# Edge lists and the sort of a graph kernel cut into pieces and moved between VectorE's bias additions; loads and first gathers reordered

**Profiler page.** How to read it: one execution, slowest core, us unless ns; L and a number is a source line. 1 busy time by engine, 2 the same in 40 slices (tenths; PEclk the granted TensorE clock), 3 DMA queues, 4 the chain that set the end, 5 groups by cost and what they waited for, 6 DMA issues and landing times.

```text
span 4306.7 us, 50378 instructions
## 1 busy us (share of the span) xinstructions
PE 3045.1 (71%) x9533; PEld 2025.7 (47%) x9533; DVE 1327.5 (31%) x2475; ACT 520.0 (12%) x941; POOL 2948.6 (68%) x3115
## 2 busy tenths in 40 slices
PE   8998876766667676677766666666666666666669
PEld 3344654444444444444444444444444444444447
DVE  6664332222221222222223323333232323333232
ACT  3342100000000000000000111111111110111110
POOL 2036777777777777777777777777777777777740
PEclk9999998888887888888887878897788887888889
DMA  8357444444444444444443333333333333333336
GB/s 224 127 193 211 131 144 137 146 132 141 146 141 131 146 141 134 134 136 136 127 143 111 114 112 113 114 113 113 114 114 112 114 114 111 114 114 114 112 90 172
DMA packets 255940, 568.86 MB, mean 132 GB/s; under 512 B 101653, under 2 KB 130965, under 8 KB 243414
## 3 DMA queue, kind: packets, MB, share of 16 engines
q0 software_dynamic: 147936, 404.16, 32.8%
q1 hardware_dynamic: 100722, 156.25, 10.7%
q10 hardware_dynamic: 7044, 6.40, 0.4%
HBM read 444.27 MB, written 122.30 MB: 132 GB/s over the span
## 4 chain that ended last, share of the span: by engine, by line
POOL 43%; PE 24%; issue 18%; DMA 6%; SPq 5%; DVE 4%; POOLq 0%; DVEq 0%; ACT 0%; ACTq 0%
POOL messages L613 43%; PE ps_q L1333 11%; PE ps_sum L1421 9%; DMA messages<-table,rows_now 6%; SPq L413 3%; PE ps_q L1618 2%; SPq L409 1%; PE ps_q L1466 1%; DVE rows_now L1037 1%; DVE h_block L1112 0%; DVE h_block L1118 0%; DVE carry L1120 0%; DMA messages<-table,edge_row 0%; PE ps_tr L1319 0%; DMA carried<-table 0%
## 5 line engine op out<-in xcount | busy, mean ns | idle before, releaser
L613 POOL DMA_INDIRECT messages<-table,rows_now x2954 | 2802.4, 949 | 909.0 <-issue 869.5
L1421 PE MATMUL ps_sum<-messages,onehot 128*128 128x256 f32 x6036 | 1922.0, 476 | 1143.4 <-DMA messages<-table,rows_now 1082.4
L1421 PEld LDWEIGHTS ps_sum<-messages,onehot 128*128 128x128 f32 x6036 | 1368.0, 236 | 1665.3 <-DMA messages<-table,rows_now 1170.3
L1333 PE MATMUL ps_q<-w_rel,x_t 128*128 128x512 f32 x1568 | 701.1, 600 | 0.6 <-ACT x_t L725 0.6
L1333 PEld LDWEIGHTS ps_q<-w_rel,x_t 128*128 128x128 f32 x1568 | 301.6, 195 | 340.9 <-issue 335.0
L916 DVE TENSOR_TENSOR table_out<-ps_q,bias 128x512 f32<-128x512 f32 x392 | 266.3, 690 | 626.8 <-PE ps_q L1333 623.0
L1038 DVE TENSOR_TENSOR onehot<-ps_tr,edge_col 128x2048 f32<-128x2048 f32 x196 | 449.1, 2291 | 0.0
L1112 DVE TENSOR_TENSOR h_block<-ps_sum,carry 128x256 f32<-128x256 f32 x98 | 41.6, 425 | 1315.3 <-PE ps_sum L1421 1315.3
L740 ACT ACTIVATE table_out<-table_out 128x512 f32<-128x512 f32 x392 | 246.3, 628 | 653.5 <-DVE table_out L916 653.5
L1118 DVE TENSOR_TENSOR h_block<-h_block,ps_sum 64x256 f32<-64x256 f32 x98 | 41.6, 424 | 752.3 <-PE ps_sum L1421 752.3
L725 ACT ACTIVATE x_t<-ps_x 128x192 f32<-128x192 f32 x97 | 27.0, 278 | 1233.6 <-PE ps_x L1319 1233.6
(11 more groups left out here) (186 smaller groups left out, 1226.3 us busy)
## 6 DMA issues: line engine op xcount, KB each, us to landing
table<-table_out SPq DMA_DIRECT2D x96, 1024.0 KB, 4.4
carried<-table SPq DMA_DIRECT2D x5632, 1.0 KB
messages<-table,rows_now POOLq DMA_INDIRECT x2954, 2.8
w_rel<-slice_weights_t SPq DMA_DIRECT2D x50, 256.0 KB, 3.7
slice_weights_t<-weights_t SPq DMA_DIRECT2D x49, 256.0 KB, 2.3
res<-in_x SPq DMA_DIRECT2D x12, 512.0 KB, 4.0
out<-table_out ACTq DMA_DIRECT2D x48, 128.0 KB, 3.3
res<-in_x SPq DMA_DIRECT2D x3, 1536.0 KB, 9.7
```

The source lines that it names most:

```text
L613: pool.indirect_dma_start(out=target, out_offset=None, in_=table, in_offset=bass.IndirectOffsetOnAxis(ap=rows, axis=0)).then_inc(semaphore ...
L1333: last = mm(ps_q[c][:, :], x_t[:, slot, k * P:(k + 1) * P], w_rel[:, k, c * bank:(c + 1) * bank], start=(k == 0), stop=(k == 1))
L1421: last = mm(ps_sum[h][:, 0:dim], onehot[:, h, t, :], source, start=(t == 0), stop=(t == tiles[-1]))
```

**Timings so far.**

- median of 3 runs: 4308.47 us
- lowest, highest: 4306.70, 4312.96 us
- profiled execution, device time: 4308.48 us
- its span, first to last instruction: 4306.7 us
- mean granted TensorE clock: 0.854
- busy: PE, DVE, ACT, POOL: 3045.1, 1327.5, 520.0, 2948.6 us

**Computes.**

```python
def rgcn_layer(x, W, b, src, dst, edge_type, num_nodes):
    xt = jnp.einsum('ni,rio->rno', x, W)
    msg = jax.nn.relu(xt[edge_type, src] + b)
    return jax.ops.segment_sum(msg, dst, num_segments=num_nodes)

x = x + two rgcn_layers(layernorm(x))      # W0, b0, then W1, b1
x = x + slice_attention(layernorm(x))      # 8 heads, 64 slices; W_fx, W_x, W_slice, W_q, W_k, W_v, W_out
```

**Modification.**

- GpSimd's six operations on the edge lists go. VectorE makes the row numbers in three pieces with one fused multiply-add each, the shifted targets and the window columns in two each, and the largest and smallest column of each half with four reductions.
- These and the sort, 29 pieces in all, are handed to `table1_block` three at a time for blocks 12 to 21; `add_bias` runs one ahead of each of its additions 2, 3 and 4. `s_sorted` is raised ahead of the comparison that makes the flag.
- SP issues the small loads one by one behind the stores of blocks 9 to 24, and `bias0` ahead of W0.
- Iteration 1's gathers are written out and read their rows from `edge_row`, so they wait for `s_used` and no more for `s_rows`.

```diff
+            sp.dma_start(bias0[:, :], b0.unsqueeze(0).to_broadcast([P, dim])).then_inc(s_bias0, 16)
             load_w(w0, s_w0)
-            sp.dma_start(bias0[:, :], b0.unsqueeze(0).to_broadcast([P, dim])).then_inc(s_bias0, 16)
...
             sp.wait_ge(s_diag_zero, 1)
+            for n in range(9, 9 + len(small)):
+                store_table(n, n, n % 2, table1)
+                sp.dma_start(*small[n - 9]).then_inc(s_small, 16)
+            for n in range(22, 22 + len(late)):
+                store_table(n, n, n % 2, table1)
+                sp.dma_start(*late[n - 22]).then_inc(s_late, 16)
+            store_table(25, 25, 1, table1)
+            with sp.Fori(13, tab_blocks // 2) as i:
...
-            step(pool.tensor_scalar(edge_row[:, real], edge_row[:, real], rels, None, ALU.mult))
-            step(pool.tensor_tensor(edge_row[:, real], edge_row[:, real], typ_i[:, real], ALU.add))
-            step(pool.tensor_scalar(edge_dst[:, real], dst_i[:, real], float(OFFSET), None, ALU.add))
...
-            step(pool.tensor_scalar(distance, edge_col[:, real], (P - 1) / 2, None, ALU.subtract))
-            step(pool.tensor_tensor(distance, distance, distance, ALU.mult))
...
             with pool.If(general == 0):
-                with pool.Fori(1, staged + 1) as i:
+                for h in range(HALVES):
+                    for t in range(QUAD, TILES):
+                        if t % QUAD == 0:
+                            pool.wait_ge(s_used[h * half_quads + t // QUAD], 2)
+                        column = slots + h * TILES + t
+                        gather_rows(messages[:, h * TILES + t, :], table1, edge_row[:, column:column + 1],
+                                    s_gathered[h * half_quads + t // QUAD])
+                with pool.Fori(2, staged + 1) as i:
                     gather_iteration(table1, i, first_quad=1)
...
-            def add_bias(n, slot, bias, stores):
+            def add_bias(n, slot, bias, stores, beside=()):
...
                 for c in range(banks):
+                    if 0 < c <= len(beside):
+                        beside[c - 1]()
                     dve.wait_ge(s_tab_mm[c], n + 1)
...
+            def table_rows_of_edges(part):
+                if part == 0:
+                    dve.wait_ge(s_edges, 16 * 12)
+                some = slice(part * edges_here // 3, (part + 1) * edges_here // 3)
+                step(vec.scalar_tensor_tensor(edge_row[:, some], edge_row[:, some], float(rels), typ_i[:, some],
+                                              ALU.mult, ALU.add))
...
+            work = (*(in_turn(table_rows_of_edges, part) for part in range(3)),
+                    *(in_turn(shifted_targets, part) for part in range(2)),
+                    *(in_turn(columns_in_window, part) for part in range(2)),
+                    *(in_turn(extreme_column, part, op) for op in (ALU.max, ALU.min) for part in range(2)),
+                    find_furthest, clip_columns, make_keys,
+                    *(in_turn(compare, buffers[n % 2], buffers[1 - n % 2], *layer) for n, layer in enumerate(layers)),
+                    split_rows, split_columns, wrap_first_iteration, bound_early_rows, flag_bounded_rows)
+            first_block, by_block = 12, banks - 1
...
+            for n in range(10, 24):
+                done = max(0, n - first_block) * by_block
+                table1_block(n, n % 2, n // 2, work[done:done + by_block] if n >= first_block else ())
```

More of the change, by code:

```diff
@@ L230, in build_program @@
         spare = onehot[:, :, :, :].rearrange("p a t c -> p (a t c)")
-        distance = spare[:, 0:groups * TILES]
         sort_a, sort_b = (spare[:, 1600 + n * sorted_edges:1600 + (n + 1) * sorted_edges] for n in range(2))
+        extremes = spare[:, 2600:2604]
         beyond = spare[:, 2400:2400 + early_tiles]
@@ L957, in find_furthest, with extreme_column @@
+            def extreme_column(part, op):
+                some = slice(part * edges_here // 2, (part + 1) * edges_here // 2)
+                column = part + (0 if op == ALU.max else 2)
+                step(vec.tensor_reduce(extremes[:, column:column + 1], edge_col[:, some], AX_X, op))
             def find_furthest():
-                dve.wait_ge(s_lists, 1)
-                step(vec.tensor_reduce(furthest[:, :], distance, AX_X, ALU.max))
-            def make_keys():
+                step(vec.tensor_scalar(extremes, extremes, (P - 1) / 2, None, ALU.subtract))
+                step(vec.tensor_scalar(extremes[:, 2:4], extremes[:, 2:4], -1.0, None, ALU.mult))
+                step(vec.tensor_reduce(furthest[:, 0:1], extremes, AX_X, ALU.max))
@@ L986, in split_keys, with split_columns, wrap_first_iteration @@
+            def split_columns():
+                step(vec.tensor_scalar(whole, keys, P - 1, None, ALU.bitwise_and))
                 step(vec.tensor_copy(edge_col[:, in_order], whole))
+            def wrap_first_iteration():
                 vec.tensor_copy(edge_row[:, iters * slots:(iters + 1) * slots], edge_row[:, 0:slots])
                 step(vec.tensor_copy(edge_col[:, iters * slots:(iters + 1) * slots], edge_col[:, 0:slots]))
-            def bound_early_rows():
-                dve.wait_ge(s_bounds, ranks)
-                parts = ((0, sorted_groups, range(QUAD)),
-                         (sorted_groups * QUAD, HALVES, range(QUAD, ranks)))
-                views = []
-                for first, count, t in parts:
-                    width = count * len(t)
-                    by_group = [tile[:, first:first + width].rearrange("p (t g) -> p g t", g=count)
-                                for tile in (early_row, beyond)]
-                    rows = edge_row[:, 0:count * TILES].rearrange("p (g t) -> p g t", t=TILES)[:, :, t.start:t.stop]
-                    bound = row_bound[:, t.start:t.stop].unsqueeze(1).to_broadcast([P, count, len(t)])
-                    last = vec.tensor_tensor(by_group[0], rows, bound, ALU.min)
-                    views.append((by_group, rows))
@@ new lines, in _ @@
+            early_views = []
+            for first, count, t in ((0, sorted_groups, range(QUAD)),
+                                    (sorted_groups * QUAD, HALVES, range(QUAD, ranks))):
+                width = count * len(t)
+                early_views.append((
+                    *(tile[:, first:first + width].rearrange("p (t g) -> p g t", g=count)
+                      for tile in (early_row, beyond)),
+                    edge_row[:, 0:count * TILES].rearrange("p (g t) -> p g t", t=TILES)[:, :, t.start:t.stop],
+                    row_bound[:, t.start:t.stop].unsqueeze(1).to_broadcast([P, count, len(t)])))
@@ L1004, in bound_early_rows, with flag_bounded_rows @@
+            def bound_early_rows():
+                for kept, _, rows, bound in early_views:
+                    last = vec.tensor_tensor(kept, rows, bound, ALU.min)
                 step(last)
-                for (kept, differs), rows in views:
+                dve.sem_inc(s_sorted, 1)
+                for kept, differs, rows, _ in early_views:
                     last = vec.tensor_tensor(differs, rows, kept, ALU.not_equal)
                 step(last)
+            def flag_bounded_rows():
@@ L1024, in _, with in_turn @@
[L1024 to L1027, removed]
-            with step.loop(tab_blocks // 2 - 14, 2 * LN_STEPS) as i:
+            def in_turn(work, *arguments):
+                return lambda: work(*arguments)
+            buffers = (sort_a, sort_b)
+            layers = [(length, apart) for length in (2, 4, 8, 16) for apart in (8, 4, 2, 1) if 2 * apart <= length]
+            work = (*(in_turn(table_rows_of_edges, part) for part in range(3)),
[5 more added lines that the diff above has]
+                    split_rows, split_columns, wrap_first_iteration, bound_early_rows, flag_bounded_rows)
```

83 lines of the change are left out of this document (37 added, 46 removed).

**Estimate beforehand.** TensorE bounds the kernel up to about 390 us, GpSimd's gathers from 444 us on. 4308.48 - 13.69 - 12.38 + 0.95 - 0.50 + 0 = 4282.9, so 4283 us; range 4279 to 4288, with rivals 4276 to 4293.

**Effect.** Change in run time: -0.64%.

The changed kernel takes 4279.48 us, the median of four runs (4276.8 to 4281.79), beside 4307.59 of the kernel before (4305.56 to 4312.96). The ratio is 0.9936, with a 95% interval from 0.9921 to 0.9951: faster, by 28 us, where 25.5 were forecast. The profiled execution takes 4278.78 us with a span of 4277.0.

What follows compares the result with a forecast made beforehand.

Steps and rivals of the forecast that it cites:

- The first stage: TensorE filling table 1, up to about 390 us: first gather some 25.6 us ahead of 273.03.
- Lists off GpSimd: Three blocks at 81 to 116 us: without GpSimd's six operations, slowdown and cold clock go, -13.69 us.
- Pieces in the gaps: Blocks 12 to 21: sorting between additions saves 12.38 us, and comes back 0.95 late (bounds 0 to 1.8).
- The start: Bias load ahead of the weights: TensorE's 0.50 us wait for block 2's norm goes, -0.5 (bounds -0.5 to +0.5).
- Small loads and the new wait for the edges: SP's loads behind single stores, and VectorE's wait for edge loads in block 12: both cost 0.
- Rows in place: Iteration 1's gathers start up to 5.8 us earlier, but win 0 (bounds -5.8 and +5.8).
- the chain: Iteration 2's gathers hang on the folded bias behind iteration 0's last quad, not on iteration 1's gathers; nothing won.
- (c): Rival: gaps in blocks 12 to 21 aren't free, 21.1 us of pieces delay the norm; 4303.0 us, 7 in 100.
- (d): Rival: TensorE's clock falls in blocks 12 to 21, some 6.9 us a block; 4351 us, 3 in 100.
- (a): Rival: reading iteration 1's rows in place pays too, iteration 2 5.8 us sooner; 4277.1 us, 8 in 100.
- (b): Rival: the moved gathers hold back iteration 0's last quad on full DMA engines; 4288.7 us, 8 in 100.
- distance: From the first gather to iteration 2's first: 171.2 us, forecast wrong if it changes by over 2 us.

Runs made afterwards that it cites:

- e2: Changed kernel with GpSimd's six edge-list operations back and the sorting pieces starting in block 16; 4300.86 us, one run.
- e11: Changed kernel with W1's loads and the 4-byte column held behind iteration 0's last gathers, pieces spread so no gap is overfull; 4274.96 us, median.
- e5: Changed kernel with the bias load behind the weight loads again; 4284.34 us, one run.
- e6: Changed kernel with all sixteen small loads bunched behind block 9's store as before; 4276.72 us, one run.
- e1: Changed kernel with iteration 1's gathers again waiting for VectorE's copy of the rows; 4280.32 us, median.
- e8: Changed kernel with the 4-byte column stored behind block 25's store and iteration 1's rows copied again; 4282.29 us, median.
- e12: The changed kernel itself, unaltered, run again on the same chip beside the last version; 4279.98 us, median.
- e10: Changed kernel with the column in six pieces behind stores 25 to 30 and W1's loads held until iteration 0's last gathers landed; 4285.45 us, median.
- e3: Changed kernel with the same 29 pieces, three a block, behind the fourth addition and not in the gaps; 4314.92 us, one run.
- e4: Changed kernel with two pieces in each gap, so all of them in blocks 12 to 16; 4288.14 us, one run.
- e7: Changed kernel with the 4-byte column stored early, behind block 25's store and not behind W1's loads; 4281.60 us, median.

**Why the prediction was right.**

**The first stage: right, 26.24 us sooner where some 25.6 were forecast.**

- *Lists off GpSimd.* Forecast -13.69, measured 34.99 to 21.56, which is -13.43: the 0.26 over 3 x 7.10 is one block of 7.35 us. e2 brings the whole stretch back by GpSimd's operations alone.
- *Pieces in the gaps.* Forecast 0.95 us late, measured 1.44. The two overfull blocks came as worked out: from first addition to first addition, block 14 takes 7.78 us (0.68 late, forecast 0.71) and block 15 7.36 (0.26, forecast 0.29). The prices per element held: 0.69 to 0.70 for 0.71, 0.56 for 0.58, 0.96 and 0.97 for 0.97. What the sum lacked is 0.06 to 0.08 us in every other block with three pieces. In such a block the transposes start, as in one without, 0.14 to 0.18 us after the norm's write ends, so the norm has no slack left for any delay; what delays it is not shown, and e11 has the same without overfull gaps.
- *The start.* Forecast -0.50 (bounds -0.5 to +0.5), measured -1.84: the cause was right, the size was not. The forecast priced the wait that stood ahead of the transposes; but the late bias held them at 16.7 us, and without it they start when the first eight matmuls end. Those ended early in this execution (5.03 us for the eight, 6.12 before), and the kernels together show 0.3 to 1.9 us (e5); that it was 1.84 here is chance as far as the runs show.
- *Small loads and the new wait for the edges.* Forecast 0, measured 0 (no wait ahead of block 12's additions 1 and 2 or of its first piece above). That bunched loads hold nothing up was true only beside GpSimd's lists; in e6 they cost 0.65.

**Rows in place: right, 0, and by the chain named.** Iteration 1's gathers start with iteration 0's, the pause moves to iteration 2, and that iteration hangs on the folded bias (405.59) behind iteration 0's last quad (389.77). e1 and e8 show the worth directly. The pause was forecast as 9 us; it is 6.45 in the profiled execution and 9.06 in e12, with the moment at which iteration 0's gathers land. e10 and e11 confirm the chain from the other side: taking W1's loads, in e11 the column too, out of that last quad's way moves iteration 2 by 4 to 10 us.

**Rivals.** (c) is refuted by e3 and e4. Its 21.1 us of pieces are 0.6 too many: the prediction's own prices sum to 20.5, and e3's 23.8 less 3.0 of the clock are 20.8. (d) had the right place, but a wrong point and price. It was to decide between 1.8 and 3.5 us of standing, at 6.9 us a block; the runs show cold blocks after 2.00, 2.39 and 3.07 us, warm ones after 2.01 and 2.82, and the sixteen matmuls of a cold block take 1.28 to 1.70 us longer there (2.60 in e2, behind 3.53 us of standing), since the clock comes back within the block (in e3 0.50 until 123 us, 1.00 from 124 on). By 1.5 us ten cold blocks would have cost 15 us and not 69, and (d) could not have ended on the slower side. (a) and (b) fall with e1.

**The 3.5 us between 4283.0 and the median.** The profiled execution lies 4.1 us under the sum of 4282.9: -1.34 (start), +0.26 and +0.49 (lists, pieces), -1.89 (distance) and -1.57 (rest). Kernels that are alike after the first gather show distances of 169.33 to 173.70 and rests of 3855 to 3869 us, so the last two carry no cause that could be named, and the prediction's test that the distance stay within 2 us was tighter than this spread: that it passed, at 1.89, says little. The forecast's own range of 4279 to 4288 holds the result.

**What to carry to other kernels.**

On an engine that paces nothing, what an instruction costs depends on the wait it stands ahead of: find the waits in its timeline, subtract what the instruction ahead of them takes, and fill them gap by gap, carrying over what is left. Before letting one queue's transfers start sooner, ask whether they are what the next stage waits for; here the awaited gathers were held up by W1's loads and the column, which nobody needed yet, and holding those back was worth more than moving the gathers. When a part of a time varies by ten microseconds between kernels that are alike there, read the stage that was edited and compare ends of stages, not totals.

**What the runs showed of the hardware that was not expected.**

- A column of 4-byte rows lands in 16.6 us (median) as 2 KB beside table stores, and in 17.2 to 21.1 us as 12 KB; table stores of 1 MB issued around the pieces land in 14.5 us instead of 3.8. The Trainium skill (DMA: Bandwidth & Descriptors, Rules for kernel authors) says that a non-contiguous last dimension becomes one descriptor per element. The trace agrees: from 190 to 225 us e7 has 3168 packets under 512 bytes where the changed kernel has 96, and the difference, 3072, is the column's number of 4-byte elements. That a sixth of them should land no sooner does not follow from it, and no run here shows why.
- TensorE's clock fell after standing 2.00 and 2.39 us but not after 2.01 and 2.82, in one kernel. Length of standing alone does not decide; a cold block lost 1.28 to 1.70 us there.
- GpSimd's operations on the edge lists stretch single VectorE operations on SBUF by up to 3.5 us, even one on a single element a partition (0.16 to 3.10), and leave the additions out of PSUM at 0.69.
